# Second attention of a two-layer block on one Trainium2 core: which engine writes the high 16-bit part of an item's sums

## The chip, the core and the metric

The kernel runs on one core of one Trainium2 chip. Its engines work side by side, each through its own queue in order: TensorE (PE in the profile, its weight loads PEld), VectorE (DVE), ScalarE (ACT), GpSimd (POOL) and SyncE (SP), which here issues transfers. They wait for each other on semaphores. The metric is the time of the whole program on the device in microseconds (us), lower being better.

## What is computed

The reference is two layers, each an attention and a feed-forward block with residual sums; x is 4 x 1024 tokens of 128 values. The change touches the third of the four blocks, the attention of the second layer, 8 heads of 64 query and key values each, with values of full width and the heads summed:

```python
Q = (x @ Wq.T).reshape(b, n, H, R)
K = (x @ Wk.T).reshape(b, n, H, R)
V = (x @ Wv.T).reshape(b, n, H, d)
attn = softmax(jnp.einsum('bnhr,bmhr->bhnm', Q, K), axis=-1)
out = jnp.einsum('bhnm,bmhd->bnd', attn, V)
```

The block ahead of it is a feed-forward with 16 routed experts, the block behind it one whose operands are rounded blockwise to 4-bit floats.

## The kernel before, in words

`phase_attend1` works through 32 items, head by head and in each head batch by batch (h, b). An item is 1024 queries by 1024 keys. It is cut into 16 units: 8 tiles of 128 keys (t) times 2 halves of 512 queries. Items run through `items` (L1841): item 0 is written out, then a hardware loop of 7 rounds with four items in its body (items 1 to 4, 5 to 8, and so on to 28), then items 29 to 31 written out. So items 5, 9, 13, 17, 21 and 25 are the first ones behind a jump back.

For precision every operand is held as two 16-bit parts, high and low. For one unit:

- TensorE, `score_exp` (L1951, L1952): two matmuls into PSUM bank EXP + half. It waits until ScalarE has read the unit two before (L1949).
- ScalarE (L2050, L2051): the exponential, once to `prob` in 32 bits (attn in the profile) and once to `phi` in 16 bits.
- GpSimd (L1917): the low part `plo` (combT in the profile), prob minus phi.
- TensorE, `values` (L1963 to L1965): three matmuls that add the unit to the item's sums in PSUM bank AV + half. Unit 14 is the last for half 0 and unit 15 for half 1. TensorE does the values of a unit three units later, so those of units 13, 14 and 15 come after the scores of units 0, 1 and 2 of the next item. The first `values` of a half in the next item write over the sums, so they wait until VectorE has taken them out (`y_lo[half]`, L1959).
- Row maxima for items ahead: TensorE computes scores once more (`score_max`, L1941, two matmuls for one tile, issued behind the even units, 12 tiles ahead), VectorE reduces them (`read_max`, L2072). Each `score_max` matmul waits for the reduction of the same half one tile before (L1940).

When an item's sums are complete they are scaled by 1/32 and split: ScalarE writes the high part `yT[:, 0]` (`move_y`, L2036, behind its units 1 and 3 of the next item), VectorE then writes the low part `yT[:, 1]` (`low_y`, L2091, in its tiles 0 and 1, behind the `read_max` there). From these TensorE projects (`project_y`, L1980 to L1982, behind units 5, 7 and 9), and VectorE divides by the sum of the exponentials and adds to x (`add_o`, L2100 and L2105). In the last three items VectorE also begins the last block for three chunks of tokens (`early_chunks`, L2109 to L2170: statistics, `normalise`, `block_scale`, `round_at`, `round_off`). Behind item 31 stand, written out, the last `move_y` and `low_y` for both halves and the last projections.

All orders are written out by hand. A semaphore's count is reached through `done(n)`.

Of the kernel before, what the change touches and what calls it, by code (L numbers as in the profile page):

```python
# [21 lines left out]
ALU = mybir.AluOpType  # L22
ACT = mybir.ActivationFunctionType
# [3 lines left out]
B, N, E = 4, 1024, 128  # L27
T = B * N
NT = T // P
TB = N // P  # L30
# [3 lines left out]
BANK = 512  # L34
# [7 lines left out]
H1, R1 = 8, 64  # L42
# [13 lines left out]
def done(n):  # L56
    return n + 1 + CREDIT


def credit(eng, *sems):  # L60

    for s in sems:
        eng.sem_inc(s, CREDIT)
# [1722 lines left out]
def phase_attend1(nc, g, a, ctx, block, before, q):  # L1786
# [8 lines left out]
    YSCALE = 2.0 ** -5  # L1795
# [3 lines left out]
    yT = sb("f_yT", [P, 2, N], F16)  # L1799
# [7 lines left out]
    ps = g.ps  # L1807
    EXP, MAX, AV, OUT = 0, 2, 4, 6
# [4 lines left out]
    s = Names()  # L1813
# [27 lines left out]
    def items(eng, body):  # L1841

        body(0, 0, True, 3)
        with eng.Fori(0, H1 - 1) as k:
            for j in range(1, 5):
                body(k + j // 4, j % 4, False, 3)
        for j in range(1, 4):
            body(H1 - 1, j, False, 3 - j)


    @block.sync
    def _(sp):
        def load(h, b, first=False):
            item = 4 * h + b

            if not first:
                sp.wait_ge(s.exp_psum, done(2 * (TB * (item - 4) + TB - 1) + 1))
            rows, tok = bass.ds(h * R1, R1), slice(b * N, (b + 1) * N)
            j = loaded[b]
            sp.dma_start(qa[b][0:R1, :], g.d_qk1[0, 0, rows, tok]).then_inc(j, 16)  # L1860
            sp.dma_start(qa[b][R1:P, :], g.d_qk1[0, 1, rows, tok]).then_inc(j, 16)
            sp.dma_start(ka[b][0:R1, :], g.d_qk1[1, 0, rows, tok]).then_inc(j, 16)
            sp.dma_start(ka[b][R1:P, :], g.d_qk1[1, 0, rows, tok]).then_inc(j, 16)
            sp.dma_start(qb[b][0:R1, :], g.d_qk1[0, 0, rows, tok]).then_inc(j, 16)
            sp.dma_start(kb[b][0:R1, :], g.d_qk1[1, 1, rows, tok]).then_inc(j, 16)

        def store_m(h, b):
            sp.wait_ge(s.m_lo, done(4 * h + b))
            for part in range(2):
                sp.dma_start(qb[b][R1 + part:R1 + part + 1, :].rearrange("a (t p) -> a t p", t=TB),  # L1870
                             m16[:, b % 2, part, :]).then_inc(m_stored[b], 16)

        for b in range(B):
            sp.sem_inc(m_stored[b], 32)
        before.stored_chunks(sp, 2)
        load(0, 0, True)
        before.store(sp, 4)
        before.stored_chunks(sp, 4)
        load(0, 1, True)
        for n in range(5, NC):  # L1880
            before.store(sp, n)
        for b in range(2, B):
            before.stored_chunks(sp, 2 * b + 2)
            load(0, b, True)
        store_m(0, 0)
        with sp.Fori(0, H1 - 1) as k:
            for b in range(B):
                store_m(k + (b + 1) // 4, (b + 1) % 4)
                load(k + 1, b)
        for b in range(1, B):  # L1890
            store_m(H1 - 1, b)
# [128 lines left out]

    @block.scalar
    def _(act):
        credit(act, s.exp_ready, s.m_hi, s.y_hi, q.xT_ready, q.silu_ready, q.hT_ready)

        def move_m(h, b):
            act.wait_ge(s.m_turned, done(4 * h + b))

            act.wait_ge(m_stored[(b + 2) % 4], 32 * (h + b // 2 + 1))
            nc.scalar.copy(m16[:, b % 2, 0, :], ps[0:TB, M_BANK, 0:P]).then_inc(s.m_hi, 1)

        def move_y(h, b, half):

            item = 4 * h + b
            act.wait_ge(s.av_ready, done(2 * (TB * item + TB - 1) + half))
            act.wait_ge(s.out_psum[-1], done(item - 1))
            nc.scalar.activation(yT[:, 0, half * BANK:(half + 1) * BANK], ps[:, AV + half, :], ACT.Copy, scale=YSCALE).then_inc(s.y_hi, 1)  # L2036

        before.act_tail()
        move_m(0, 0)

        def item_steps(h, b, first, left):
            after = (h + (b + 1) // 4, (b + 1) % 4)
            before = (h - 1 if b == 0 else h, (b - 1) % 4)
            for t in range(TB):
                for half in range(2):
                    unit = 2 * (TB * (4 * h + b) + t) + half
                    act.wait_ge(s.exp_psum, done(unit))
                    act.wait_ge(s.av_ready, done(unit - 8))
                    at = slice(half * BANK, (half + 1) * BANK)
                    nc.scalar.activation(prob[:, t % 4, at], ps[:, EXP + half, :], ACT.Exp)  # L2050
                    nc.scalar.activation(phi[:, t % 4, at], ps[:, EXP + half, :], ACT.Exp).then_inc(s.exp_ready, 1)  # L2051
                    if half == 1 and t in (0, 1) and not first:
                        move_y(*before, t)
                if t == 5 and left >= 1:
                    move_m(*after)

        items(act, item_steps)
        for half in range(2):
            move_y(H1 - 1, B - 1, half)

    @block.vector
    def _(dve):
        credit(dve, s.max_read, s.max_joined, s.negm_ready, s.m_lo, *s.o_read, *s.y_lo)
        credit(dve, q.var_ready, q.xn_ready, q.xq_begun, q.hid_ready, q.hq_begun, q.y_ready)
        dve.sem_inc(q.dchain, START_LINKS * EARLY)
        dve.sem_inc(q.xq_begun, EARLY)
# [1 line left out]
        def read_max(h, b, t, bank=MAX):  # L2068
            tile = TB * (4 * h + b) + t
            for half in range(2):  # L2070
                dve.wait_ge(s.max_psum, done(2 * tile + half))
                nc.vector.tensor_reduce(mx[:, b, t, half:half + 1], ps[:, bank + half, :], AX.X, ALU.max).then_inc(s.max_read, 1)  # L2072

        def join_max(h, b):
            item = 4 * h + b
            dve.wait_ge(s.max_read, done(2 * (TB * item + TB - 1) + 1))
            dve.wait_ge(s.m_turned, done(item - 2))
            nc.vector.tensor_reduce(negm[:, b % 2, :], mx[:, b, :, :], AX.X, ALU.max, negate=True).then_inc(s.max_joined, 1)
            dve.wait_ge(s.max_joined, done(item))
            nc.vector.tensor_scalar(negm[:, b % 2, :], negm[:, b % 2, :], SHIFT, None, ALU.add).then_inc(s.negm_ready, 1)  # L2080
# [2 lines left out]
            dve.wait_ge(s.m_hi, done(4 * h + b))  # L2083
            nc.vector.tensor_tensor(m16[:, b % 2, 1, :], ps[0:TB, M_BANK, 0:P], m16[:, b % 2, 0, :], ALU.subtract).then_inc(s.m_lo, 1)

        def low_y(h, b, half):

            item = 4 * h + b
            at = slice(half * BANK, (half + 1) * BANK)
            dve.wait_ge(s.y_hi, done(2 * item + half))  # L2090
            nc.vector.scalar_tensor_tensor(yT[:, 1, at], ps[:, AV + half, :], YSCALE, yT[:, 0, at], ALU.mult, ALU.subtract).then_inc(s.y_lo[half], 1)  # L2091

        def add_o(h, b, k):


            item = 4 * h + b
            group, bank = GROUPS[k], out_bank(k)
            dve.wait_ge(s.out_psum[k], done(item))
            sums = ps[:, bank, 0:len(group) * VC].rearrange("p (r c) -> p r c", c=VC)[:, :, P]
            nc.vector.reciprocal(rl[:, b % 2, group[0]:group[-1] + 1], sums).then_inc(s.rl_ready, 1)  # L2100
            dve.wait_ge(s.rl_ready, len(GROUPS) * item + k + 1)
            for r in group:
                at = (r - group[0]) * VC
                x = g.x[:, b * TB + r, :]
                ins = nc.vector.scalar_tensor_tensor(x, ps[:, bank, at:at + P], rl[:, b % 2, r:r + 1], x, ALU.mult, ALU.add)  # L2105
            ins.then_inc(s.o_read[k], 1)
# [13 lines left out]
        scale, inv, c = q.tx.scale[:, :], q.tx.inv[:, :], q.early_c[:, :]  # L2120
# [58 lines left out]
        def item_steps(h, b, first, left):  # L2179
            after = lambda x: (h + (b + x) // 4, (b + x) % 4)  # L2180
            before = (h - 1 if b == 0 else h, (b - 1) % 4)
            for t in range(TB):
                ahead = (t + LEAD) // TB
                if ahead <= left:
                    read_max(*after(ahead), (t + LEAD) % TB)
                if t in (0, 1) and not first:
                    low_y(*before, t)
                if t in (3, 4, 5) and not first:
                    add_o(*before, t - 3)
                if left >= 1:  # L2190
                    if t == 3:
                        join_max(*after(1))
                    if t == 5:
                        split_m(*after(1))
                early_chunks(b, t, left)

        items(dve, item_steps)
        for half in range(2):
            low_y(H1 - 1, B - 1, half)
        for k in range(len(GROUPS)):  # L2200
            add_o(H1 - 1, B - 1, k)

# [309 lines left out]
```

## Time and profile before

| | us |
|---|---|
| median of 3 runs | 2229.55 (2228.36 to 2238.91) |
| the profiled execution | 2230.54 |
| its span, first to last instruction | 2228.7 |
| TensorE busy | 1991.5 (89%) |
| VectorE busy | 1618.8 (73%) |
| ScalarE busy | 1343.3 (60%) |
| GpSimd busy | 1107.5 (50%) |

The second attention takes the stretch from about 1328 to 2082 us of the span. In the profile's rows a matmul of 512 columns is shown for 0.38 us, with modelled ends, while one starts 0.216 us behind the other at the full clock; a wait of TensorE is therefore read from the distance of two starts. A row with x2 is two instructions in a row. The profile names the releaser of a wait from the semaphore event that came last.

### The profile page before, as it was taken

The numbers are of one execution on the slowest core, as the hardware profiler recorded it, in microseconds if no ns is written. First come the engines' busy times: TensorE is split into PE (matmuls) and PEld (weight loads), VectorE is DVE, ScalarE is ACT, GpSimd is POOL, SyncE is SP. The second block draws the span as 40 slices with busy tenths as digits, with TensorE's granted clock in tenths as the row PEclk, the third lists the DMA queues.
The fourth block names the chain that finished last, engine by engine and source line by source line (L and its number), as shares of the span: only waits on it lengthen the run. The fifth ranks groups of instructions, "written<-read, shape, count | busy, mean of one in ns | idle before, by whom it ended". The sixth has DMA issues, their size and how long they took to land. (4 is left out here: it accounts for less than half of the span.)

```text
span 2228.7 us, 56143 instructions
## 1 busy us (share of the span) xinstructions
PE 1991.5 (89%) x17787; PEld 1012.5 (45%) x17787; DVE 1618.8 (73%) x3426; ACT 1343.3 (60%) x2148; POOL 1107.5 (50%) x994
## 2 busy tenths in 40 slices
PE   4788999999999999995599979999999999999775
PEld 3534444444444444445244424444444444444444
DVE  4977888888888888866677766566656666667896
ACT  2245666666666666663355547777877777778421
POOL 1432322222233222234254538777877778778565
PEclk7779999999999999997799979999999999999897
DMA  5621222112222211100012341111111111110000
GB/s 132 187 54 47 54 53 51 50 50 51 53 53 53 53 51 50 50 24 1 1 48 75 110 127 29 44 29 29 43 29 29 43 29 29 43 29 2 0 15 24
DMA packets 127064, 107.24 MB, mean 48 GB/s; under 512 B 39636, under 2 KB 102724, under 8 KB 126956
## 3 DMA queue, kind: packets, MB, share of 16 engines
q1 hardware_dynamic: 120544, 99.83, 16.9%
q10 hardware_dynamic: 6412, 6.18, 1.0%
q8 instruction: 42, 0.69, 0.1%
q14 instruction: 66, 0.54, 0.1%
HBM read 76.01 MB, written 29.53 MB: 47 GB/s over the span
## 5 line engine op out<-in xcount | busy, mean ns | idle before, releaser
L1103 DVE TENSOR_REDUCE b_mx<-psum 128x1 f32<-128x512 f32 x1024 | 664.0, 686 | 148.6 <-PE psum L920 83.4
L1087 ACT ACTIVATE b_prob<-psum 128x1024 f32<-128x1024 f32 x512 | 524.4, 1024 | 327.2 <-PE psum L952 327.1
L1917 POOL TENSOR_TENSOR combT<-attn,f_phi 128x512 f16<-128x512 f32 x512 | 587.0, 1157 | 182.0 <-ACT f_phi L2051 152.4
L2072 DVE TENSOR_REDUCE f_mx<-psum 128x1 f32<-128x512 f32 x512 | 328.6, 683 | 170.1 <-PE psum L1941 169.8
L2050 ACT ACTIVATE attn<-psum 128x512 f32<-128x512 f32 x512 | 308.0, 602 | 176.2 <-PE psum L1952 167.0
L1000 PE MATMUL psum<-b_prob,combT 128*32 128x256 f32 x4096 | 329.1, 393 | 1.5 <-ACT b_prob L1087 0.5
L852 POOL COPY combT<-v 128x64 f32 (+1 forms) x64 | 15.7, 246 | 604.4 <-PE psum L1000 594.8
L2051 ACT ACTIVATE f_phi<-psum 128x512 f16<-128x512 f32 x512 | 306.2, 598 | 0.0
L952 PE MATMUL psum<-x,b_toep 128*128 128x79 f16 (+1 forms) x4224 | 268.4, 208 | 0.0
L952 PEld LDWEIGHTS psum<-x,b_toep 128*128 128x128 f16 x4224 | 236.7, 99 | 9.3 <-issue 2.6
L855 POOL TENSOR_TENSOR x<-flip,grev 128x1024 f16<-128x1024 f16 x128 | 240.7, 1901 | 0.0
L1951 PE MATMUL psum<-f_qk 128*128 128x512 f16 x512 | 196.3, 383 | 22.5 <-ACT f_phi L2051 15.1
L1963 PE MATMUL psum<-f_phi,v 128*128 128x512 f16 x512 | 195.3, 381 | 2.0 <-POOL combT L1917 2.0
L1952 PE MATMUL psum<-f_qk 128*128 128x512 f16 x512 | 195.8, 382 | 0.0
L1964 PE MATMUL psum<-f_phi,v 128*128 128x512 f16 x512 | 194.8, 380 | 0.0
L1965 PE MATMUL psum<-combT,v 128*128 128x512 f16 x512 | 194.8, 380 | 0.0
L1941 PE MATMUL psum<-f_qk 128*128 128x512 f16 x512 | 162.1, 387 | 7.7 <-DVE f_mx L2072 3.9
L920 PE MATMUL psum<-b_toep,x 128*128 128x286 f16 (+2 forms) x640 | 149.9, 268 | 0.0
L1690 POOL TENSOR_TENSOR wT<-wT 128x512 f16<-128x512 f32 x72 | 83.4, 1159 | 94.9 <-ACT wT L1635 94.9
L2091 DVE SCALAR_TENSOR_TENSOR f_yT<-psum,f_yT 128x512 f16<-128x512 f32 x64 | 44.2, 691 | 88.4 <-ACT f_yT L2036 88.4
L920 PEld LDWEIGHTS psum<-b_toep,x 128*128 128x128 f16 x640 | 51.4, 97 | 114.3 <-issue 114.3
L1000 PEld LDWEIGHTS psum<-b_prob,combT 128*32 128x32 f32 x4096 | 81.1, 108 | 44.2 <-ACT b_prob L1087 1.0
(321 smaller groups left out, 3391.4 us busy)
## 6 DMA issues: line engine op xcount, KB each, us to landing
f_qk<-d_qk SPq DMA_DIRECT2D x192, 128.0 KB, 2.9
d_qk<-e_qk SPq DMA_DIRECT2D x64, 256.0 KB, 2.6
b_toep<-d_line SPq DMA_DIRECT2D x128, 64.0 KB
b_q<-d_q SPq DMA_DIRECT2D x128, 54.0 KB
d_k<-a_qk SPq DMA_DIRECT2D x48, 128.0 KB, 2.3
b_toep<-d_line SPq DMA_DIRECT2D x128, 32.0 KB
b_q<-b_m SPq DMA_DIRECT2D x256, 1.0 KB
b_q<-d_q SPq DMA_DIRECT2D x128, 27.0 KB
```

The source lines that it names most:

```text
L855: ins = nc.gpsimd.tensor_tensor(diag[:, b, part, :, :], g.flip16[:, :].rearrange("p (a n) -> p a n", a=1).to_broadcast([P, TB, P]), gates. ...
L920: return nc.tensor.matmul(ps[:, bank, n0 - c0:n1 - c0], diag[:, b, 0, t, :], toep[:, b, 0, u:u + n1 - n0], start=False, stop=True, skip_gr ...
L952: last = nc.tensor.matmul(ps[:, bank, at + x:at + y], toep[:, b, tp, blk * P:(blk + 1) * P], diag[:, b, dp, qt, x:y], start=False, stop=(t ...
L1000: last = nc.tensor.matmul(ps[32 * c:32 * c + VW, AV, 0:2 * P], vs[:, b, t, :], prob[:, t % 4, c * 2 * P:(c + 1) * 2 * P], start=t == 0, st ...
L1087: nc.scalar.activation(prob[:, t % 4, :].rearrange("p (a n) -> p a n", a=2), ps[:, EXP + 2 * (t % 2):EXP + 2 * (t % 2) + 2, :], ACT.Exp).t ...
L1103: nc.vector.tensor_reduce(mx[:, b, t, half:half + 1], ps[:, bank, :], AX.X, ALU.max).then_inc(s.max_read, 1)
L1917: nc.gpsimd.tensor_tensor(plo[:, t % 4, at], prob[:, t % 4, at], phi[:, t % 4, at], ALU.subtract).then_inc(s.plo_ready, 1)
L1951: nc.tensor.matmul(ps[:, EXP + half, :], ka[b][:, keys], qa[b][:, queries], start=True, stop=False)
L1952: nc.tensor.matmul(ps[:, EXP + half, :], kb[b][:, keys], qb[b][:, queries], start=False, stop=True).then_inc(s.exp_psum, 1)
L2050: nc.scalar.activation(prob[:, t % 4, at], ps[:, EXP + half, :], ACT.Exp)
L2051: nc.scalar.activation(phi[:, t % 4, at], ps[:, EXP + half, :], ACT.Exp).then_inc(s.exp_ready, 1)
L2072: nc.vector.tensor_reduce(mx[:, b, t, half:half + 1], ps[:, bank + half, :], AX.X, ALU.max).then_inc(s.max_read, 1)
```

## The change

The high part is written by VectorE instead of ScalarE. ScalarE's `move_y` goes, at its 62 places behind units 1 and 3 and its two places behind the last item. VectorE's `low_y` becomes `split_y` at the same places: it waits for the item's last `values` of this half and for the last projection of the item before (`out_psum[-1]`), writes the high part with one `tensor_scalar`, waits for that write on the semaphore `y_hi`, and then writes the low part as before.

```diff
     @block.scalar
-        def move_y(h, b, half):
-
-            item = 4 * h + b
-            act.wait_ge(s.av_ready, done(2 * (TB * item + TB - 1) + half))
-            act.wait_ge(s.out_psum[-1], done(item - 1))
-            nc.scalar.activation(yT[:, 0, half * BANK:(half + 1) * BANK], ps[:, AV + half, :], ACT.Copy, scale=YSCALE).then_inc(s.y_hi, 1)
...
                     nc.scalar.activation(phi[:, t % 4, at], ps[:, EXP + half, :], ACT.Exp).then_inc(s.exp_ready, 1)
-                    if half == 1 and t in (0, 1) and not first:
-                        move_y(*before, t)
...
         items(act, item_steps)
-        for half in range(2):
-            move_y(H1 - 1, B - 1, half)
     @block.vector
-        def low_y(h, b, half):
+        def split_y(h, b, half):
 
             item = 4 * h + b
             at = slice(half * BANK, (half + 1) * BANK)
+            dve.wait_ge(s.av_ready, done(2 * (TB * item + TB - 1) + half))
+            dve.wait_ge(s.out_psum[-1], done(item - 1))
+            nc.vector.tensor_scalar(yT[:, 0, at], ps[:, AV + half, :], YSCALE, None, ALU.mult).then_inc(s.y_hi, 1)
             dve.wait_ge(s.y_hi, done(2 * item + half))
             nc.vector.scalar_tensor_tensor(yT[:, 1, at], ps[:, AV + half, :], YSCALE, yT[:, 0, at], ALU.mult, ALU.subtract).then_inc(s.y_lo[half], 1)
...
                 if t in (0, 1) and not first:
-                    low_y(*before, t)
+                    split_y(*before, t)
...
         items(dve, item_steps)
         for half in range(2):
-            low_y(H1 - 1, B - 1, half)
+            split_y(H1 - 1, B - 1, half)
```

The credit of `y_hi` moves from ScalarE to VectorE. Nothing else changes.

## Rows read from the trace of the kernel before

**Rows 1.** Busy time by engine over items 1 to 30: stretch, then each engine's

```profile
1354.00:2059.00 705.00, 683.91 (x3623) 318.64 (x3621) 440.24 (x991) 545.79 (x1053) 551.89 (x484) 1.00 0.12 31
```

**Rows 2.** Waits, 1354 to 2078 us: total, times, longest

```profile
DVE f_yT L2091 <- ACT f_yT L2036: 86.8, 61, 4.7
...
PEld psum L1951 <- ACT f_phi L2051: 39.2, 43, 1.5
```

**Rows 3.** Timeline of TensorE, start of an ordinary item: start, duration, line

```profile
1662.46 0.38 PE L1965 MATMUL psum<-combT,v 128*128 128x512 f16 x1
...
1664.41 0.38 PE L1952 MATMUL psum<-f_qk 128*128 128x512 f16 x1
1664.92 0.39 PE L1951 MATMUL psum<-f_qk 128*128 128x512 f16 x1
...
1666.09 0.38 PE L1963 MATMUL psum<-f_phi,v 128*128 128x512 f16 x1
...
1667.33 0.39 PE L1963 MATMUL psum<-f_phi,v 128*128 128x512 f16 x1
```

**Rows 4.** Timeline of ScalarE in the same item, last row the next item

```profile
1663.28 0.60 ACT L2036 ACTIVATE f_yT<-psum 128x512 f16<-128x512 f32 x1
1663.76 0.62 ACT L2050 ACTIVATE attn<-psum 128x512 f32<-128x512 f32 x1
...
1665.87 0.60 ACT L2036 ACTIVATE f_yT<-psum 128x512 f16<-128x512 f32 x1
...
1686.26 0.60 ACT L2036 ACTIVATE f_yT<-psum 128x512 f16<-128x512 f32 x1
```

**Rows 5.** Timeline of VectorE in the same item; in brackets the idle time before

```profile
1663.92 0.69 DVE L2091 SCALAR_TENSOR_TENSOR f_yT<-psum,f_yT 128x512 f16<-128x512 f32 x1 [1.69 <-ACT f_yT L2036]
1664.53 1.28 DVE L2072 TENSOR_REDUCE f_mx<-psum 128x1 f32<-128x512 f32 x2
1666.51 0.69 DVE L2091 SCALAR_TENSOR_TENSOR f_yT<-psum,f_yT 128x512 f16<-128x512 f32 x1 [0.70 <-ACT f_yT L2036]
```

**Rows 6.** One group of VectorE's by line (busy, mean ns), and two timeline rows

```profile
L2138 DVE TENSOR_SCALAR wT<-psum 128x512 f32<-128x512 f32 x3 | 2.1, 691 | 0.1
...
2076.30 0.70 DVE L2142 TENSOR_TENSOR psum<-psum,wT 128x512 f32<-128x512 f32 x1
2077.03 0.69 DVE L2143 TENSOR_TENSOR wT<-psum,hx_scale 128x512 f32<-128x512 f32 x1
```

**Rows 7.** Timeline at the start of item 13, behind a jump back

```profile
1637.82 0.60 ACT L2050 ACTIVATE attn<-psum 128x512 f32<-128x512 f32 x1 [1.33 <-issue]
...
1639.43 0.69 DVE L2091 SCALAR_TENSOR_TENSOR f_yT<-psum,f_yT 128x512 f16<-128x512 f32 x1 [4.25 <-ACT f_yT L2036]
...
1640.43 0.39 PE L1951 MATMUL psum<-f_qk 128*128 128x512 f16 x1 [0.87 <-ACT f_phi L2051]
```

**Rows 8.** Windows of TensorE: stretch, length, busy, granted clock, DMA

```profile
1445.30:1450.10 4.80, 2.36 (x10) 1.00 0.49 103
1541.40:1546.20 4.80, 2.33 (x10) 1.00 0.30 91
1635.70:1640.50 4.80, 2.45 (x11) 1.00 0.49 115
...
1919.70:1924.50 4.80, 2.77 (x12) 1.00 0.39 121
...
1641.60:1645.00 3.40, 3.40 (x10) 0.50 0.00 0
```

**Rows 9.** Timeline of item 31 and of the split behind it

```profile
2061.00 0.69 DVE L2091 SCALAR_TENSOR_TENSOR f_yT<-psum,f_yT 128x512 f16<-128x512 f32 x1 [0.32 <-ACT f_yT L2036]
...
2061.47 0.38 PE L1963 MATMUL psum<-f_phi,v 128*128 128x512 f16 x1 [1.32 <-POOL combT L1917]
...
2080.05 0.69 DVE L2091 SCALAR_TENSOR_TENSOR f_yT<-psum,f_yT 128x512 f16<-128x512 f32 x1 [0.35 <-ACT f_yT L2036]
...
2081.87 0.22 PE L1980 MATMUL psum<-wv,f_yT 128*128 128x129 f16 x1 [0.39 <-DVE x L2105]
```

More of the change, by code:

```diff
@@ L2022, in _ @@
     def _(act):
-        credit(act, s.exp_ready, s.m_hi, s.y_hi, q.xT_ready, q.silu_ready, q.hT_ready)
+        credit(act, s.exp_ready, s.m_hi, q.xT_ready, q.silu_ready, q.hT_ready)
         def move_m(h, b):
@@ L2042, in item_steps @@
             after = (h + (b + 1) // 4, (b + 1) % 4)
-            before = (h - 1 if b == 0 else h, (b - 1) % 4)
             for t in range(TB):
@@ L2057, in _ @@
         items(act, item_steps)
-        for half in range(2):
-            move_y(H1 - 1, B - 1, half)
     @block.vector
     def _(dve):
-        credit(dve, s.max_read, s.max_joined, s.negm_ready, s.m_lo, *s.o_read, *s.y_lo)
+        credit(dve, s.max_read, s.max_joined, s.negm_ready, s.m_lo, *s.o_read, s.y_hi, *s.y_lo)
         credit(dve, q.var_ready, q.xn_ready, q.xq_begun, q.hid_ready, q.hq_begun, q.y_ready)
```

## The prediction, made before the changed kernel was run

> **What bounds the kernel now.** I read the windows view first. Over items 1 to 30 TensorE is busy for 683.91 of 705 us, GpSimd for 551.89, ScalarE for 545.79 and VectorE for 440.24 [rows 1]. So TensorE bounds this stage; a cheaper ScalarE brings nothing by its share, and the change can only win where TensorE stands still, at most 21 us in this stretch. The waits view says for whom it stands: its weight loads wait 39.2 us for ScalarE's phi, and VectorE itself waits 86.8 us for ScalarE's f_yT, the operation that goes [rows 2]. (Waits of weight loads include time hidden under a running matmul.)
>
> The timeline then gives the places. In an ordinary item, measured from ScalarE's first f_yT at 1663.28 as zero, TensorE stands three times. (a) The second score matmul of unit 3 starts at 1664.41; the next should start 0.22 later, but starts at 1664.92: 0.29 us. (b) Two score matmuls and two L1941 for the maxima follow from 1664.92 and would put values(0) at 1665.78; it starts at 1666.09: 0.30 us, and the only wait of an L1941 is for VectorE's reductions. (c) values(1) starts at 1667.33 where the run of matmuls since 1666.09 (five times 0.216) would have it at 1667.17: 0.16 us [rows 3]. Together 0.75 us of an item of 22.98 us (1663.28 to 1686.26) [rows 4]. Three causes, one root: (a) phi of unit 2 is late because f_yT holds ScalarE from 1663.28 to 1663.76; (b) the reductions at 1664.53 stand behind low_y, which waited 1.69 us for f_yT; (c) by the code values(1) also waits for y_lo[1], low_y of half 1, which ran at 1666.51 to 1667.20 because f_yT started at 1665.87 only [rows 4, 5]. The same pattern repeats, within 0.03 us, in 21 items (2 to 28 without those behind a jump back); in items 29 and 30 the three waits are 0.21, 0.30 and 0.09.
>
> **The change, part by part.** *ScalarE loses f_yT.* It gives back 0.48 us each (1663.28 to the next start at 1663.76) [rows 4]. Unit 2's second score matmul starts two steps of 0.216 behind the L1965 of 1662.46 and is complete 0.38 later, at 1663.27 [rows 3], so the exponential starts at about 1663.31 and phi is out some 0.45 us earlier; wait (a) of 0.29 goes whole.
>
> *VectorE gains one tensor_scalar per split.* No row of this stage shows it from PSUM to 16 bits. The nearest is tensor_scalar from PSUM to 32 bits, 0.691 us; low_y, PSUM to 16 bits with two inputs, also takes 0.69 [rows 5, 6]. I take 0.69. As bounds, 0.66 from below, and above 0.70, the longest 128x512 elementwise row here [rows 6]. The wait on its own write costs what linked operations show: 2076.30 + 0.70 to 2077.03 is 0.03 us [rows 6]. One split is then 0.69 + 0.03 + 0.69 = 1.41 us, against 0.69 before.
>
> *VectorE no longer waits for ScalarE, but for the sums.* Behind the waiting split stand the two reductions of its tile, and TensorE's next score_max waits for those. Half 0 is complete at 1662.46 + 0.38 = 1662.84 [rows 3], VectorE is free since 1663.92 - 1.69 = 1662.23 [rows 5]. High part 1662.89 to 1663.58, low part 1663.61 to 1664.30, reductions from 1664.23 (they start 0.08 before the end of an unlinked neighbour: 1663.92 + 0.69 against 1664.53 [rows 5]). Before: 1664.53. So they are 0.30 us earlier although VectorE does more. TensorE's second L1941 follows by 0.30, and wait (b) keeps about 0.29, but starts 0.29 earlier: what ends last there is now VectorE's own chain. Split of half 1: reductions end at 1665.51, high part 1665.43 to 1666.12, low part 1666.15 to 1666.84, values(1) at 1666.97 (0.13 behind, as 1667.20 to 1667.33 before) against 1667.33. Gain 0.36 us per item; TensorE would be there at 1666.87, so (c) shrinks to 0.1 and the item to 22.62 us. 21 x 0.36 = 7.6 us. The same steps for items 29 and 30 give 0.21 each (0.4), and 0.5 for item 1. The wait for out_psum is for a projection of half an item ago: nothing.
>
> *The six items behind a jump back.* ScalarE starts late there for want of instructions (1.33 us of "issue" ahead of unit 1), and TensorE stands before units 2, 3 and 4; the last of these waits, 1.0 us by the starts, ends at 1640.43 [rows 7]. The 0.48 us of f_yT stood in that chain, so 0.48 is gained. VectorE waited 4.25 us for f_yT there [rows 7]; now it splits half 0 in that time, so its reductions leave the path and the 0.30 of wait (b) goes too. 0.78 x 6 = 4.7 us.
>
> *The clock.* [...] In the 4.8 us up to the end of the last wait TensorE is busy for 2.36 and 2.45 us ahead of the two falls; at the four places without a fall it is 2.33, 2.38, 2.77 and 2.81 (the first and the third stand in [rows 8]). With 0.48 us of wait less in the stretch the low ones become about 2.8, as much as the two highest, which kept the clock. I take both falls as gone. By the starts of the matmuls these two places lost 1.4 and 1.5 us (seven matmuls 0.21 later each), together 2.8. [...]
>
> *Item 31 and the end.* VectorE is nearly full with early_chunks; its only idle time there is 0.32 us ahead of the second low_y. TensorE's values(0) wait 1.32 us for GpSimd until 2061.47, whatever VectorE does [rows 9]; the later y_lo[0] (about 2060.2) is under that cover, and y_lo[1] (about 2062.9) takes 0.3 us that the next wait for GpSimd would have taken anyway. But two more high parts, 1.44 us, less the 0.32, move VectorE from 2077.72 (the end of L2143) [rows 6] to 2078.8. Then both halves in a row: 4 x 0.69 with links, end at 2081.56 instead of 2080.05 + 0.69 = 2080.74. ScalarE used to do half 1's high part beside low_y of half 0; that overlap is lost. add_o and the projection at 2081.87 [rows 9] follow: a loss of 0.8 us, nothing covers it.
>
> Sum: 7.6 + 0.4 + 0.5 + 4.7 - 0.8 = 12.4 us from waits, and 2.8 from the clock: 15.2. Against the profiled execution's 2230.54 us (span 2228.7 and 1.8 around it; 1.0 over the median 2229.55): 2215.3, say 2215.
>
> **A rule weighed.** Rows of VectorE on a PSUM operand of 512 elements stand at 0.69 to 0.70 us whatever the operation [rows 6]. [...]
>
> **The rivals.** 1, forecast (0.57): as above, 2215. 2 (0.20): the waits shrink as worked out but the clock still falls in two places (there, or elsewhere in the stage, since the busy time ahead did not decide alone): 2230.5 - 12.4 = 2218. Speaks for it: two falls without a clear difference from the others. 3 (0.03): the high part runs at double rate, a little over half of 0.69, so about 0.4 us. Then the reductions start 0.3 earlier still and (b) and (c) close as well: 0.74 instead of 0.36 in 21 items, 8 us more: 2207. 4, a wait takes the place of the removed one behind the jumps (0.14): VectorE's loop body grows by 24 instructions; if it starves as ScalarE does, by 1.33 us [rows 7], once more than now and not covered by the idle 4.25, then 6 x 1.33 = 8 us come back: 2223. Against it: the cover is three times as long. 5, slower (0.06): VectorE becomes the bound at the start of each item. Its chain high, low, reductions, high, low contains the high part twice ahead of values(1), so each 0.1 us on its price costs 0.2 per item; the gain of 0.36 is gone from 0.87 us on. At 1.2 us, twice what ScalarE takes, an ordinary item is 0.66 longer: 21 x 0.66 = 14, less 5 at the jumps, plus 2 at the end: 2241. Against it: no VectorE row of 128x512 is over 0.70.
>
> **How the numbers follow.** The likeliest is 1: 2215. The price bounds 0.66 to 0.70 move it by -1 to +0.5, the clock elsewhere by some us. 0.5%, about what a measurement of this kernel can tell from no change, is 11.1 us: the line is 2218.4. Case 2 lies on it and goes half to each side. Faster: nearly all of 1, half of 2, and 3, 0.65. Same: the rest of 2, 4 and a little of 1, 0.29. Slower: 0.06. Range 2207 to 2225: from case 3 to case 4 with 2 us for the clock elsewhere, without 5.
>
> **What would show it.** Right: no L2036; ordinary items 22.6 us apart; VectorE's first split starts 0.05 us behind the last values of its half and lasts 1.41; wait (a) gone, (b) still 0.3, (c) 0.1; L1951's wait for ScalarE in the waits view down to what the jumps leave; granted clock 1.00 in all of items 1 to 30; the first Silu stage 0.8 us later than item 31's end had it. Wrong: a tensor_scalar row away from 0.69, an item longer than 22.8, a wait of VectorE labelled issue behind the jumps, or a clock of 0.50 there.

## The result and the profile after

The changed kernel takes 2204.71 us, median of 8 runs (2203.42 to 2223.34), against 2228.95 us, median of 8 runs of the kernel before (2219.00 to 2270.44). The ratio is 0.9921, 95% interval [0.9895, 0.9946]: 0.8% faster. The forecast of 2215 against 2229.55 was a ratio of 0.9935, inside the interval; the time itself lies 2 us below the forecast range of 2207 to 2225.

The first lines of the changed kernel's page; the third is from its costliest groups (busy, mean ns, idle before and by whom):

```profile
span 2201.8 us, 56156 instructions
...
PE 1982.8 (90%) x17787; PEld 1019.7 (46%) x17787; DVE 1660.6 (75%) x3490; ACT 1315.6 (60%) x2084; POOL 1104.7 (50%) x994
...
L2060 DVE TENSOR_REDUCE f_mx<-psum 128x1 f32<-128x512 f32 x512 | 328.7, 683 | 174.5 <-PE psum L1941 173.9
```

64 operations moved: VectorE has 3490 instead of 3426, ScalarE 2084 instead of 2148. VectorE's busy time rose by 41.8 us and the span fell by 26.9.

The windows view of the changed kernel (stretch, length, then busy time and count of TensorE, its weight loads, VectorE, ScalarE, GpSimd, then the clock), most of items 1 to 30, to be held against [rows 1]; the second line is the start of item 5, behind a jump back, against [rows 8]:

```profile
1346.00:2030.00 684.00, 672.12 (x3617) 319.73 (x3616) 477.65 (x1040) 518.26 (x990) 549.92 (x484) 1.00 0.13 33
1436.20:1441.00 4.80, 3.13 (x14) 0.97 (x13) 3.96 (x6) 3.69 (x8) 2.52 (x3) 1.00 0.65 124
```

TensorE now stands for 11.9 us of 684 (684.00 less 672.12), against 21 of 705. Behind the jump it is busy for 3.13 us where it was 2.33 to 2.81, and from item 1 to the end of item 31 the granted clock is never at 0.50.

The changed kernel by line, 1280 to 2080 us (busy, mean ns, idle before):

```profile
L2080 DVE TENSOR_SCALAR f_yT<-psum 128x512 f16<-128x512 f32 x64 | 43.9, 686 | 20.3 <-PE psum L1965 20.2
...
L2082 DVE SCALAR_TENSOR_TENSOR f_yT<-psum,f_yT 128x512 f16<-128x512 f32 x64 | 44.3, 692 | 2.2
```

The high part costs 0.686 us, the value I had taken (0.69). And the waits of the changed kernel from 1354 to 2078 us (total, times, longest), against [rows 2]; the last line is the same from 1340 to 2030 us:

```profile
DVE f_yT L2080 <- PE psum L1965: 19.5, 29, 0.7
...
PEld psum L1951 <- ACT f_phi L2043: 23.4, 42, 1.5
PEld psum L1941 <- DVE f_mx L2060: 16.7, 46, 0.5
...
ACT f_phi L2043 <- issue: 4.9, 6, 1.3
```

Where VectorE waited 86.8 us for f_yT, it now waits 19.5 us for TensorE's sums. TensorE's weight loads wait 23.4 instead of 39.2 us for phi. The last line, a wait of ScalarE's for nothing that the profile shows, became the lesson of this case.

The timeline of the changed kernel at an ordinary item, TensorE and then VectorE, against [rows 3] and [rows 5]:

```profile
1666.59 0.38 PE L1965 MATMUL psum<-combT,v 128*128 128x512 f16 x1
...
1668.53 0.38 PE L1952 MATMUL psum<-f_qk 128*128 128x512 f16 x1
1668.75 0.38 PE L1951 MATMUL psum<-f_qk 128*128 128x512 f16 x1
...
1669.18 0.88 PE L1941 MATMUL psum<-f_qk 128*128 128x512 f16 x2
1669.90 0.38 PE L1963 MATMUL psum<-f_phi,v 128*128 128x512 f16 x1
...
1671.08 0.39 PE L1963 MATMUL psum<-f_phi,v 128*128 128x512 f16 x1
```

```profile
1667.01 0.69 DVE L2080 TENSOR_SCALAR f_yT<-psum 128x512 f16<-128x512 f32 x1 [0.65 <-PE psum L1965]
1667.73 0.69 DVE L2082 SCALAR_TENSOR_TENSOR f_yT<-psum,f_yT 128x512 f16<-128x512 f32 x1
1668.34 1.28 DVE L2060 TENSOR_REDUCE f_mx<-psum 128x1 f32<-128x512 f32 x2
1669.54 0.68 DVE L2080 TENSOR_SCALAR f_yT<-psum 128x512 f16<-128x512 f32 x1
1670.25 0.69 DVE L2082 SCALAR_TENSOR_TENSOR f_yT<-psum,f_yT 128x512 f16<-128x512 f32 x1
```

Count in steps of 0.216 us from start to start. Wait (a) is gone (1668.53 to 1668.75). Wait (b) is 0.29 (1669.18 plus two steps is 1669.61, the values start at 1669.90; the x2 row of 0.88 us holds it). Wait (c) is 0.10. One split takes 1.41 us, 1667.01 to 1668.42.

**Where the time went.** I cut each profiled execution at the first exponential of an item. "Items 1 to 29" is the distance from that of item 1 to that of item 29: 28 items, of which 12 lie in the six pairs made of an item whose end runs through the jump and the one behind it, and 16 elsewhere.

| us | before | after | less |
|---|---|---|---|
| start to item 0 | 1329.65 | 1323.26 | 6.4 |
| item 0 | 21.40 | 20.84 | 0.56 |
| items 1 to 29 | 660.87 | 641.92 | 18.95 |
| of it, six pairs at the jumps | 293.33 | 280.56 | 12.77 |
| of it, the other 16 items | 367.54 | 361.36 | 6.18 |
| items 29 to 31 | 43.94 | 43.33 | 0.61 |
| last exponential to last projection | 6.04 | 6.93 | -0.89 |
| last exponential to the end of the span | 152.70 | 152.31 | 0.39 |

The second attention gives 0.56 + 18.95 + 0.61 - 0.89 = 19.2 us, where the forecast had 15.2. Another 6.4 us lie ahead of it, in code that the change doesn't touch, and 1.3 behind it. The 0.56 us of item 0 are of the clock and not of the change: TensorE's granted clock is 0.50 until 4.8 us into item 0 in this execution of the kernel before, until 3.4 us into it in the changed kernel's, and in all fourteen profiled executions item 0 takes 20.84 or 20.85 us where that time is 3.4 us or less, 21.40 and 21.47 where it is 4.8 and 4.9. The experiments ask where the 4 us over the forecast come from, and whether the 6.4 belong to the change.

### The profile page after: what moved, and what is told of

Its sections match the earlier page's. It is cut to its first block, busy times and chain, and to the rows that moved or that the text cites. A ratio compares the mean times of both kernels' runs of the same rounds, so it can differ in the third digit from the quotient of the medians.

```text
span 2201.8 us, 56156 instructions
## 1 busy us (share of the span) xinstructions
PE 1982.8 (90%) x17787; PEld 1019.7 (46%) x17787; DVE 1660.6 (75%) x3490; ACT 1315.6 (60%) x2084; POOL 1104.7 (50%) x994
## 3 DMA queue, kind: packets, MB, share of 16 engines
q10 hardware_dynamic: 6412, 6.18, 1.0%
## 4 chain that ended last, share of the span: by engine, by line
PE 36%; DVE 9%; issue 3%; ACT 1%; POOL 1%; SPq 0%; DVEq 0%; DMA 0%; ACTq 0%; POOLq 0%
PE psum L1963 4%; PE psum L1965 4%; PE psum L1964 4%; PE psum L1941 4%; PE psum L1951 4%; PE psum L1952 4%; PE psum L382 2%; PE psum L384 2%; PE psum L383 2%; DVE f_mx L2060 1%; DVE f_yT L2080 1%; PE psum L1980 1%; DVE e_qk L1758 1%; PE psum L1982 1%; PE psum L1981 1%
## 5 line engine op out<-in xcount | busy, mean ns | idle before, releaser
L382 PE MATMUL psum<-x,w 128*128 128x512 f16 (+1 forms) x208 | 79.9, 384 | 11.2 <-DVE e_qk L1758 4.7
```

## The experiments

The whole time moves by more than most of these edits, for reasons ahead of the stage (last section), so each is read mainly by "items 1 to 29", and by the ratio where it was timed. All numbers of one kernel are from its profiled execution.

**The same kernel once more.**

> The changed kernel once more, beside the kernel before. Theory A (the waits worked out in the prediction shrink, and ScalarE's late instructions behind the six jumps fall one instruction later): first exponential of item 1 to that of item 29 again 641.9 us (before 660.9), ratio 0.992 within 0.003; what differs from 641.9 by over 1 us can only lie outside this stretch. Rival R (the 27 us between the two profiled spans come partly from the state of the execution, not from the change): the stretch moves by several us from one execution to the next.

Items 1 to 29 took 643.19 us (641.92 the first time), an ordinary item 22.58 both times, item 0 started at 1337.96. Timed against the kernel before: 2211.15 us, median of 10, ratio 0.9911 [0.987, 0.9952]. Two executions of one kernel agree in the ordinary items to 0.01 us; at the jumps they differ by 1.3 us in all (281.83 against 280.56 us for the six pairs), where less than 1 was expected, and ahead of item 0 by 14.7 us. So the 6.4 us ahead need no cause in the change. The second attention's gain stands, but a difference at the jumps of about 1 us between two executions says nothing, and items 1 to 29 gained 17.7 us by this execution where the first gave 18.95.

**One and sixteen instructions ahead of ScalarE's loop.** The changed kernel, with

```diff
+    s.pad = sem("f_pad")
         credit(act, s.exp_ready, s.m_hi, q.xT_ready, q.silu_ready, q.hT_ready)
+        for _ in range(16):          # in pad1: range(1)
+            act.sem_inc(s.pad, 1)
```

which counts a semaphore that nobody waits for.

> The changed kernel with one more instruction (a semaphore increment nobody waits for) on ScalarE ahead of its items, so that its code starts the loop where the kernel before does. Theory P (3 us of the gain behind the jumps come from where ScalarE's code lies: its wait for instructions falls between attn and f_phi of unit 1 now, and fell ahead of attn of unit 1 before): the issue waits return to attn, together about 7.7 us instead of 4.9, the six jumps cost 0.3 to 0.6 us more each, items 1 to 29 take 644 to 645 us instead of 641.9, total 2.5 us more. Rival Q (the whole gain behind the jumps comes from the missing f_yT): 641.9 and the same waits.

> The changed kernel with 16 more such instructions on ScalarE ahead of its items. Theory P: the place at which ScalarE waits a second time moves up by 16 instructions, ahead of unit 0, and merges with the first wait: no issue wait inside units 0 and 1, the waits of TensorE behind each jump shrink from 1.6 to 2.6 us to about 1.1, items 1 to 29 in about 637 us, total 4 to 5 us less than the changed kernel. Rival Q: no difference from the changed kernel. Third possibility: the first wait grows by as much as the second was, and nothing is gained.

pad1: items 1 to 29 in 644.27 us, 2.35 more than after but only 1.08 more than after_again; timed 2214.38, ratio 0.9924 [0.9885, 0.9963]. pad16: 632.96 us, 9.0 less than after, about twice what was expected, since the first wait went too; timed 2202.0, ratio 0.9904 [0.9853, 0.9955]. Ordinary items are 22.58 us in both.

The timeline of ScalarE at the same place, unit 0 to unit 1 of item 5, in three kernels. First the changed kernel:

```profile
1436.32 0.60 ACT L2042 ACTIVATE attn<-psum 128x512 f32<-128x512 f32 x1 [1.80 <-PE psum L1952]
...
1437.29 0.60 ACT L2042 ACTIVATE attn<-psum 128x512 f32<-128x512 f32 x1
1438.88 0.60 ACT L2043 ACTIVATE f_phi<-psum 128x512 f16<-128x512 f32 x1 [0.99 <-issue]
```

With one instruction more (pad1):

```profile
1436.08 0.60 ACT L2045 ACTIVATE attn<-psum 128x512 f32<-128x512 f32 x1 [1.66 <-PE psum L1953]
...
1438.78 0.60 ACT L2045 ACTIVATE attn<-psum 128x512 f32<-128x512 f32 x1 [1.61 <-issue]
```

With sixteen more (pad16):

```profile
1432.56 0.60 ACT L2045 ACTIVATE attn<-psum 128x512 f32<-128x512 f32 x1
...
1434.07 0.60 ACT L2045 ACTIVATE attn<-psum 128x512 f32<-128x512 f32 x1 [0.42 <-PE psum L1953]
```

One instruction more moves ScalarE's wait labelled issue by one operation: from between attn and phi of unit 1 to ahead of attn, where both operations are late. The place of the wait is plain in all six jumps; its length is less so, 1.61 against 0.99 us here and 9.4 against 4.9 us in the stage, with 6.4 in after_again. With sixteen ScalarE has no wait labelled issue in the stage at all. The 1.80 and 1.66 us of wait ahead of unit 0 are gone as well: the profile puts them down to TensorE, yet they go with nothing changed for TensorE. The view of DMA queues (packets, MB, share) of 1400 to 1950 us shows what goes with them. The changed kernel:

```profile
q14 instruction: 31, 0.25, 0.2%
```

and pad16:

```profile
q14 instruction: 1, 0.01, 0.0%
```

Six jumps back bring 31 transfers of instructions, or one, by where the loop lies. The kernel before has the line with 31 too, and after_again with 32. The waits go with the transfers: 4.9 us of issue on ScalarE with 31, none with 1. That ScalarE waits for these transfers is my reading of that; no view ties one wait to one transfer.

**The credit alone.** The kernel before, with the credit of y_hi moved as in the change and nothing else.

```diff
-        credit(act, s.exp_ready, s.m_hi, s.y_hi, q.xT_ready, q.silu_ready, q.hT_ready)
+        credit(act, s.exp_ready, s.m_hi, q.xT_ready, q.silu_ready, q.hT_ready)
-        credit(dve, s.max_read, s.max_joined, s.negm_ready, s.m_lo, *s.o_read, *s.y_lo)
+        credit(dve, s.max_read, s.max_joined, s.negm_ready, s.m_lo, *s.o_read, s.y_hi, *s.y_lo)
```

> The kernel before with one instruction less on ScalarE ahead of its items (the credit of y_hi is given by VectorE); all moves stay. Theory P: the second wait behind each jump falls between attn and f_phi of unit 1, as in the changed kernel; items 1 to 29 take 657 to 658 us instead of 660.9 (or 1.5 to 3 less again if the clock no longer falls), total 3 us less than before. Rival Q: no difference from the kernel before.

The six pairs took 287.55 us instead of 293.33, 5.8 less, with ordinary items at 22.96 as before. The wait moved to ahead of phi, here at item 5:

```profile
1450.81 0.60 ACT L2050 ACTIVATE attn<-psum 128x512 f32<-128x512 f32 x1
1452.42 0.60 ACT L2051 ACTIVATE f_phi<-psum 128x512 f16<-128x512 f32 x1 [1.01 <-issue]
```

Its total is 4.8 us in six, as in after (4.9), where before had 7.7 ahead of attn. And the clock did not fall in items 1 to 31. Of the 5.8 us, the two pairs with a fall gave 1.86 and 2.20, the other four 0.72, 0.45, 0.59 and -0.04, mean 0.43; so about 2.6 us (six times 0.43) are the placement and 3.2 the falls, each with the 1.3 us in mind by which two executions of one kernel differ here. By the starts of the matmuls, as in the prediction, it was 2.8 for the falls and 3.0 for the placement. From here to after the six pairs lose another 287.55 - 280.56 = 6.99 us: that is what the change does beyond its credit, where the working of the prediction gives 6 x (0.36 + 0.78) = 6.84. So close a match is luck: against after_again it would be 5.7. Nor is it the missing f_yT alone, since ScalarE's loop is also 24 instructions shorter. Timed as a whole, 5.8 us don't show: 2224.99, ratio 0.9992 [0.9951, 1.0033], since 6 us are 0.3% and item 0 started 5.7 us later in the profiled one.

**The kernel before, aligned.** Fifteen such increments in the kernel before, which still has its own of y_hi.

> The kernel before with 15 increments ahead of ScalarE's items (its own credit of y_hi is the sixteenth), all moves kept. Theory P (ScalarE's loop then lies in two blocks of instructions): no issue waits, all jumps 45.93 us for two items as ordinary ones, items 1 to 29 643.1 us instead of 660.9, total 15 us less than before, so most of what the profiled spans of before and after differ by in this stage can be had without the change; then the change proper is worth 643.1 - 633.0 = 10 us. Rival P2 (its loop body is 24 instructions longer and still doesn't fit): issue waits stay, elsewhere.

Items 1 to 29 in 643.02 us, no issue wait of ScalarE's, 2 instruction transfers; timed 2207.47, ratio 0.9933 [0.9899, 0.9967]. So fifteen idle instructions give the unchanged kernel nearly as much in this stage as the change did. Compared aligned to aligned, the change is worth 643.02 - 632.96 = 10.06 us in these 28 items: 0.38 us an item away from the jumps and 0.34 in the six pairs, so there is no late start left for it to help. The expectation's numbers came out; its two blocks, and a loop that fits or doesn't, were a guess of mine: the runs show the waits and the transfers, and not what holds the instructions.

**One half only.** The changed kernel, aligned, with the high part of the other half by ScalarE at its old place; half0_only leaves VectorE that of half 0, half1_only that of half 1.

```diff
+                    if half == 1 and t == 1 and not first:   # half1_only: t == 0
+                        move_y(*before, t)
...
+            if half == 0:                                    # half1_only: half == 1
                 nc.vector.tensor_scalar(yT[:, 0, at], ps[:, AV + half, :], YSCALE, None, ALU.mult).then_inc(s.y_hi, 1)
+            else:
+                dve.wait_ge(s.y_act, done(item))
```

> Only half 0's high part on VectorE; half 1's stays with ScalarE behind unit 3. With 16 increments ahead of ScalarE's items, as in pad16, so that no jump disturbs. Theory A (the chains of the prediction): waits (a) and (b) as in the changed kernel, but y_lo of half 1 is late again for ScalarE's f_yT at 2.5 us, so values(1) gains 0.07 only: ordinary item 22.90 us (22.97 before, 22.58 changed), items 1 to 29 642 us. Rival L (each f_yT taken off ScalarE gives its share): half of the gain, 22.77 us, 638 us.

> The other half: half 1's high part on VectorE, half 0's stays with ScalarE behind unit 1; 16 increments as in pad16. Theory A: (a) 0.29 and (b) 0.30 stay, only (c) shrinks by 0.06: ordinary item 22.91 us, items 1 to 29 642 us. The two halves alone then give 0.13 together where both give 0.39. Rival L: 22.77 us.

Ordinary items: 22.96 us with half 0 alone, 22.89 with half 1 alone, against 22.96 with neither (before_aligned) and 22.58 with both. Items 1 to 29 took 643.02 and 640.94 us, where 642 was expected of both. One execution each took 2244.69 and 2203.67 us; item 0 started at 1363.73 in the first, 43 us later than in the second, so the whole times are no comparison of the edits. The two halves give nothing and 0.07 alone, and 0.38 together. The forecast of 0.07 for half 0 alone missed: it gives nothing. Why stands in the timeline of half0_only, ScalarE, VectorE and TensorE:

```profile
1710.22 0.60 ACT L2053 ACTIVATE attn<-psum 128x512 f32<-128x512 f32 x1 [0.43 <-PE psum L1953]
...
1711.19 0.60 ACT L2039 ACTIVATE f_yT<-psum 128x512 f16<-128x512 f32 x1
...
1711.83 0.69 DVE L2099 SCALAR_TENSOR_TENSOR f_yT<-psum,f_yT 128x512 f16<-128x512 f32 x1 [1.02 <-ACT f_yT L2039]
...
1712.65 0.39 PE L1964 MATMUL psum<-f_phi,v 128*128 128x512 f16 x1 [0.31 <-POOL combT L1918]
```

(a) is gone and (b) is 0.29, but (c) is 0.47 (the matmul ahead starts at 1711.96 and this one at 1712.65, where 1712.18 was due). The profile names GpSimd; VectorE's low part, which the same values wait for by the code, ends at 1712.52, 0.13 ahead, the distance that it always has. ScalarE's f_yT for half 1 comes behind unit 3's exponentials, and those did not start earlier with the rest: what (a) gave is taken back at (c). The moves of the two halves are links of one chain: priced one by one they come to 0.07, together to 0.38.

**The high part twice.** pad16 with the same operation once more, into a buffer that nobody reads.

```diff
+            nc.vector.tensor_scalar(twice[:, :], ps[:, AV + half, :], YSCALE, None, ALU.mult)
             nc.vector.tensor_scalar(yT[:, 0, at], ps[:, AV + half, :], YSCALE, None, ALU.mult).then_inc(s.y_hi, 1)
```

> pad16 with every high part done twice on VectorE, the first time into a buffer that nobody reads. Theory A: VectorE's chain decides at values(1); two more operations of 0.69 less 0.08 of overlap each, 1.22 us: ordinary item 23.80 us, items 1 to 29 667 us, so a high part of about 0.85 us would have made the change worth nothing in ordinary items. Rival S (VectorE has slack, it waits 174 us of the stage for maxima): 22.6 to 22.9 us.

An ordinary item is 23.77 us, 1.19 more than 22.58, for an operation that adds 0.61 us to VectorE's queue (0.69 less the 0.08 by which unlinked ones overlap): both copies ahead of values(1) count, 2 x 0.61 = 1.22. Items 1 to 29 took 666.28 us, 33.3 more than pad16; the one execution took 2275.24 us. VectorE's chain, as the prediction's slower case had it, is what ends last at the start of each item, and what is added to a split is paid twice in an item.

**The low parts behind the reductions.** If that chain decides, the low part of half 0 shouldn't stand ahead of the reductions. VectorE writes the high part of half 0 in tile 0, both low parts in tile 1, and ScalarE the high part of half 1, one unit earlier than before (behind unit 2).

```diff
-                if t in (0, 1) and not first:
-                    split_y(*before, t)
+                if t == 0 and not first:
+                    high_y(*before)
+                if t == 1 and not first:
+                    for half in range(2):
+                        low_y(*before, half)
...
+                    if half == 0 and t == 1 and not first:   # ScalarE
+                        move_y(*before, t)
```

> Meant to take all three waits: VectorE writes the high part of half 0 behind the reductions of its tile 0, ScalarE that of half 1 behind unit 2 instead of unit 3, and VectorE writes both low parts behind the reductions of tile 1; 16 increments as in pad16. Theory A: reductions 0.7 us earlier than in the changed kernel, (b) goes; y_lo of half 1 at 2.8 us against TensorE's 3.3, (c) goes: ordinary item 22.20 us, items 1 to 29 622 to 623 us, the loss of 0.9 us behind item 31 gone; total 10 us less than pad16. Rival: TensorE's values(0) now waits for the low part of half 0 (0 to 0.2 us), item 22.4 us, 628 us.

> The changed kernel with 8 increments instead of 16 ahead of ScalarE's items. If the second wait for instructions moves up with each instruction, it now falls ahead of unit 0 and the first wait stays: jumps of 45.8 to 46.3 us for two items, between pad1 (46.9 to 47.5) and pad16 (45.27). If the loop fits already, 45.27 and no issue wait.

The ordinary item of spread is 22.26 us (22.20 expected) and items 1 to 29 take 623.56, 9.4 less than pad16. VectorE, then TensorE, in the timeline of spread:

```profile
1655.82 0.69 DVE L2093 TENSOR_SCALAR f_yT<-psum 128x512 f16<-128x512 f32 x1 [0.65 <-PE psum L1966]
1656.47 1.29 DVE L2074 TENSOR_REDUCE f_mx<-psum 128x1 f32<-128x512 f32 x2
1657.67 1.28 DVE L2100 SCALAR_TENSOR_TENSOR f_yT<-psum,f_yT 128x512 f16<-128x512 f32 x2
...
1657.99 0.59 PE L1942 MATMUL psum<-f_qk 128*128 128x512 f16 x2
1658.48 0.39 PE L1964 MATMUL psum<-f_phi,v 128*128 128x512 f16 x1
```

The reductions start 0.65 us behind the high part, where they were 1.33 behind in after. The pair of L1942 shows 0.59 instead of 0.88 us, so wait (b) is gone but for 0.06; wait (c) is gone. Two things were changed at once, the order on VectorE and the engine and place of half 1's high part, and no run parts them. The loss behind item 31 was to go and did not: from the last exponential to the last projection it is 6.48 us, against 6.04 before and 6.93 after. Timed 2191.55, median of 4, ratio 0.9881 [0.9801, 0.9962]. pad8, eight increments instead of sixteen, is pad16 again: 632.94 us, pairs of 45.26 each, 2198.72 us in one execution. So 8 and 16 increments do alike, and 0 and 1 do not; where between 1 and 8 the boundary lies was not tried.

**The best version again, beside the aligned one.**

> The same kernel as spread, more rounds, beside pad16. Items 1 to 29 again 623.6 us. If nothing outside the stage differs, 9.4 us less for items 1 to 29 and 0.6 less for items 29 to 31, so 10 us less than pad16 in the median. Rival: the first attention, whose time moves by up to 40 us from one execution to the next, hides it.

> The same kernel as pad16. Items 1 to 29 again 633.0 us, jumps 45.27 us for two items, no issue wait; median 10 us above spread_again, about 9 us under the changed kernel.

spread: 2187.14 us, median of 6, ratio 0.9834 [0.9782, 0.9885]; items 1 to 29 623.56 once more. pad16: 2195.83, ratio 0.9854 [0.9805, 0.9903]; 632.94. In the stage they are 9.4 us apart, to 0.02 both times; the medians are 8.7 apart, and the two ratios' intervals overlap. Both are below the kernel before; that spread beats pad16 rests on the stage distances.

## Why the prediction was right, and where it was not

**Ordinary items: right.** 22.58 us, where 22.62 was worked out, and half0_only, half1_only, twice and spread bear the chain out. (a) gone, (b) 0.29 for a forecast 0.29, (c) 0.09 to 0.10 for 0.10. The 16 items away from the jumps gave 6.18 us, for 16 x 0.36 = 5.8.

**The new operation: right.** 0.686 us for 0.69, 0.03 to its low part, 1.41 a split. No run shows the double rate of rival 3, from which the 2207 at the low end of the range comes: the 64 high parts took 0.686 us each, as long as VectorE's other operations of this size (the low part 0.692).

**The jumps: mechanism right, one term missing.** The 0.78 us per jump fits what the credit experiment leaves for the change, 6.99 or 5.7 us by the two executions of the changed kernel, against 6.84 with the ordinary part. What it has over an ordinary item's gain needs a late ScalarE: with no late start the pairs gain 0.34 us an item, about as the rest. What the prediction took for fixed was the late start itself, 1.33 us of issue in [rows 7]; and it did not see that a wait of 1.6 to 1.9 us ahead of unit 0 at each jump, which the profile gives to TensorE, is of the same kind: in pad16 it is gone with the waits of issue. It belongs to where ScalarE's loop lies, and one credit instruction fewer ahead of the loop moved it: some 3 us less by itself (2.6 to 3.0). The diff's last lines, read as bookkeeping, were costed at nothing. This term is the largest part of the 4 us by which the stage's gain of 19.2 us is over the 15.2 forecast. The other 1.0 us is 0.4 over the forecast in the rest of items 1 to 29, 0.56 in item 0, which go with the clock, 0.2 in items 29 to 31, and 0.1 less at the end. By after_again the gain is 1.3 us smaller, so only some 3 of the 4 us are firm.

**The clock: right in its result, its reason not shown.** The two falls of the kernel before are one from 1450.5 and the one of [rows 8]; the first in the windows view of before (columns as above):

```profile
1450.50:1453.90 3.40, 3.40 (x9) 1.12 (x8) 2.30 (x4) 2.00 (x5) 3.06 (x3) 0.50 0.00 0
```

At this granted clock of 0.50 one matmul of 512 columns starts 0.43 us behind the other (1451.37, 1451.80, 1452.23), where it is 0.216 at 1.00. Both falls are gone for 2.8 us, or 3.2 by the pairs. But they are gone in the kernel before as well, once its credit moves, without any f_yT going, and of the fourteen profiled executions only the first of all, of the kernel before, has a fall in items 1 to 30. That shorter waits keep the clock was an estimate from six places, of which one with 2.33 us of busy time ahead kept it and ones with 2.36 and 2.45 lost it; it wasn't tested by itself. The two executions of pad16 speak for caution. In item 31 TensorE waits 1.71 us for GpSimd in both; here are the 4.8 us up to the same point behind that wait and the 3.4 us that follow, first in pad16, then in pad16_again (columns as above):

```profile
2019.69:2024.49 4.80, 2.99 (x15) 1.02 (x13) 4.69 (x17) 4.05 (x8) 3.01 (x5) 1.00 0.00 0
2024.49:2027.89 3.40, 3.32 (x22) 1.51 (x21) 3.23 (x7) 1.09 (x2) 3.40 (x4) 1.00 0.00 0
...
2022.40:2027.20 4.80, 2.99 (x14) 1.02 (x12) 4.69 (x17) 4.06 (x8) 3.01 (x5) 1.00 0.00 0
2027.20:2030.60 3.40, 3.40 (x9) 1.20 (x8) 3.23 (x7) 1.08 (x2) 3.40 (x4) 0.50 0.00 0
```

TensorE was busy for 2.99 us in both, and the clock fell in one (item 31, from its first to its last exponential, took 21.40 us there and 20.13 in the other). So one execution of a kernel doesn't tell whether its falls will come again, and that the forecast 2.8 us came out may be luck.

**Item 31 and the end: right.** The loss is 0.89 us for 0.8. The changed kernel's VectorE at the end, against [rows 9]:

```profile
2051.66 0.69 DVE L2134 TENSOR_TENSOR wT<-psum,hx_scale 128x512 f32<-128x512 f32 x1
2052.38 0.69 DVE L2080 TENSOR_SCALAR f_yT<-psum 128x512 f16<-128x512 f32 x1
2053.11 0.69 DVE L2082 SCALAR_TENSOR_TENSOR f_yT<-psum,f_yT 128x512 f16<-128x512 f32 x1
...
2054.43 0.69 DVE L2082 SCALAR_TENSOR_TENSOR f_yT<-psum,f_yT 128x512 f16<-128x512 f32 x1
```

The four parts in a row begin when VectorE is through with the early chunks, which the two more high parts of item 31 have pushed back.

**The rivals.** The clock falling still, VectorE starving behind the jumps (no issue wait of VectorE's; its first split in item 5 waits 0.74 us for TensorE's sums and starts 0.51 us behind the start of their last matmul, 0.42 in an ordinary item) and VectorE as a new bound that costs more than it gives were not seen. The last one's slope is real: 0.2 us per item for each 0.1 us on the high part is what the doubled operation measured (1.19 for 0.61). By that slope the change would lose in ordinary items from about 0.88 us on, an estimate from 22.58, 22.96 and this slope; the measured price was 0.686.

**The time 2 us below the range.** The stage alone would have given 2230.5 - 19.2 = 2211.3. The rest, 6.4 us ahead of item 0 and 1.3 behind the stage, is of code that both kernels share, and the second profiled execution of the changed kernel had item 0 start 8.3 us later than before had it. The range held no term for that. The 6.4 us go with the clock and not with the change: in the first attention TensorE's granted clock was 0.50 for 18.4 us in the kernel before and for 6.1 in the changed one, and the stage took 8.0 us longer (last section).

## What to carry to other kernels

- Before pricing an operation's removal, look for waits labelled issue right behind a hardware loop's jump and for the count of instruction transfers. If they are there, try a few idle instructions ahead of the loop first: here that gave 17.9 us in the stage without touching the work (660.87 to 643.02, some 3 of them two falls of the clock), and a change to the code is otherwise measured together with its placement.
- An operation on an engine that is 60% busy can still be worth 0.4 us of every item, where it stands ahead of the one result that the bounding engine waits for. Two that stand in one chain can give almost nothing one by one (0 and 0.07 us) and 0.38 together. Putting the reductions ahead of the low parts, with half 1's high part back on ScalarE but one unit earlier, gave another 0.32.
- With a part of the program that varies by itself, cut the span at named instructions and compare the stages; the medians come last. And take a second profile of the same kernel: here it showed that 1.3 us at the jumps, and a fall of the clock, can come and go by themselves.

## What was not expected of the hardware

- A jump back costs by where the loop's instructions lie. In six jumps it was 31 or 32 instruction transfers with 4.8 to 9.4 us of waits labelled issue on ScalarE and a further 1.66 to 1.80 us ahead of unit 0 (item 5) that carry TensorE's name, or 1 to 4 transfers and no such wait. pad1, pad8 and pad16 differ from the changed kernel by 1, 8 and 16 instructions. No other positions were tried.
- The first attention, with the same instructions in every kernel, took between 863 and 903 us from the first to the last start of its exponentials. By tile, in after and in half0_only:

```profile
L1087 ACT ACTIVATE b_prob<-psum x512: 1024/1024/1027, 132.7 to 995.9; 128x1024 f32<-128x1024 f32 x171
```

```profile
L1087 ACT ACTIVATE b_prob<-psum x512: 1023/1023/1025, 133.6 to 1035.1; 128x1024 f32<-128x1024 f32 x171
```

  The exponentials last equally long; they start later. The changed kernel had 863.2 and then 879.6. The windows view of the same two stretches, columns as above, shows TensorE busy for longer and its granted clock lower in the second:

```profile
132.70:995.90 863.20, 827.53 (x11892) 421.37 (x11896) 701.12 (x1331) 548.54 (x637) 253.12 (x187) 1.00 0.19 50
...
133.60:1035.10 901.50, 841.41 (x11892) 426.10 (x11895) 700.57 (x1331) 548.98 (x638) 252.86 (x187) 0.98 0.20 49
```

  Over all fourteen profiled executions the time of this stage goes with the part of it in which TensorE's granted clock was 0.50: 863 to 865 us with 6 to 12 us of that, 871.2 (before) with 18.4, 879.0 and 879.6 (before_credit, after_again) with 23.1 and 23.7, 901.4 and 903.3 (half0_only, twice) with 43.8 and 45.9. Why the clock falls more often in one execution than in the next stays open.
